# Transposes of the second image pair's input in four PSUM banks, four of twelve groups issued around the variance products

### What is the reference?

```python
x = x + conv_branch(_ln_c(x))            # (4, 32, 32, 384) float32
t = tokens(x);  t = t + ffn(_ln_t(t))

def conv_branch(x, ...):
    xh, z = split(x @ in_proj_w.T)       # 384 -> 192 + 192
    xc = silu(conv3x3_depthwise(xh) + conv_b)
    ...                                  # scan in 4 directions, summed: y
    y = (y - mean(y)) / sqrt(var(y) + 1e-5) * out_norm_g + out_norm_b
    y = y * silu(z)
    return y @ out_proj_w.T
```

### Which lines change?

The groups of transposes rotate through banks 4 to 7 in place of banks 0 and 1, so that a group waits for the copy four groups earlier. For the second pair, TensorE issues groups 0 to 2 ahead of the first variance product, group 3 ahead of the second, and groups 4 to 11 behind both; the wait for the second subtraction of the mean, which read banks 0 and 1, is gone. ScalarE copies groups 0 and 1 behind the first square, 2 behind the second, 3 behind the first square root, 4 to 7 ahead of the first affine step and 8 to 11 ahead of the second; before, it was 0 to 3 ahead of the first affine step, 4 to 7 ahead of the second, and 8 to 11 behind both.

```diff
 def xT_out(p, qs):
-    a.activation(xnT[b][:, k, h * HALF:(h + 1) * HALF], bank[q % 2], ACT.Copy).then_inc(s_xT, 1)
+    a.activation(xnT[b][:, k, h * HALF:(h + 1) * HALF], bank[4 + q % 4], ACT.Copy).then_inc(s_xT, 1)
...
     a.activation(squares[p][:, :, cs], y3[:, :, cs], ACT.Square).then_inc(s_sq, 1)
+    if p + 1 < PAIRS:
+        xT_out(p + 1, (2,) if h else (0, 1))
...
      .then_inc(s_std2, 1)
+    if p + 1 < PAIRS and h == 0:
+        xT_out(p + 1, (3,))
...
     if p + 1 < PAIRS:
-        xT_out(p + 1, range(4 * h, 4 * h + 4))
+        xT_out(p + 1, range(4 * h + 4, 4 * h + 8))
...
 if p + 1 < PAIRS:
-    xT_out(p + 1, range(8, 12))
     front(p + 1)
...
-def rows_of_x(p):
-    for q in range(12):
+def rows_of_x(p, qs):
+    for q in qs:
...
-        if q >= 2:
-            pe.wait_ge(s_xT, p * 12 + q - 1)
+        if q >= 4:
+            pe.wait_ge(s_xT, p * 12 + q - 3)
         for t in range(4):
-            ins = pe.transpose(bank[q % 2][:, t * P:(t + 1) * P],
+            ins = pe.transpose(bank[4 + q % 4][:, t * P:(t + 1) * P],
...
 for h in range(2):
+    if p + 1 < PAIRS:
+        rows_of_x(p + 1, (3,) if h else (0, 1, 2))
     pe.wait_ge(s_sq, 2 * p + h + 1)
...
 if p + 1 < PAIRS:
-    pe.wait_ge(s_yc, 2 * p + 2)
-    rows_of_x(p + 1)
+    rows_of_x(p + 1, range(4, 12))
     in_projection(p + 1)
```

More of the change, by code:

```diff
@@ L1172, in _ @@
                 if p == 0:
-                    rows_of_x(0)
+                    rows_of_x(0, range(12))
                     in_projection(0)
```

### What did one profiled run look like?

The page is one execution under the profiler, slowest core; times in us unless marked ns, Lnnn a source line. Parts: engine busy times, 40 slices in busy tenths (PEclk is TensorE's granted clock), DMA queues, the critical chain, the costliest instruction groups (busy, mean ns, idle before and its releaser), DMA issues.

```text
span 1866.1 us, 18341 instructions
## 1 busy us (share of the span) xinstructions
PE 1544.8 (83%) x5333; PEld 790.5 (42%) x5334; DVE 1459.0 (78%) x1564; ACT 1080.2 (58%) x1959; POOL 1309.5 (70%) x498
## 2 busy tenths in 40 slices
PE   5956887887888888995787788888788959999997
PEld 2433343333343334453343333344344645555554
DVE  5679999998999997847999999999997752233222
ACT  3877777876777754557777787777775311111110
POOL 1568999998999981416899999999997121222222
PEclk9988999998999998987799999999999969999999
DMA  3293435436434321129443543443433570111110
GB/s 122 79 323 136 132 102 180 136 99 212 133 98 147 106 80 61 52 94 326 138 135 97 177 139 98 139 142 103 132 114 102 205 263 31 47 47 43 47 51 18
DMA packets 107235, 228.00 MB, mean 122 GB/s; under 512 B 18222, under 2 KB 31057, under 8 KB 103312
## 3 DMA queue, kind: packets, MB, share of 16 engines
q1 hardware_dynamic: 102160, 213.02, 34.4%
q0 software_dynamic: 4992, 14.01, 2.4%
HBM read 183.93 MB, written 44.40 MB: 122 GB/s over the span
## 4 chain that ended last, share of the span: by engine, by line
PE 32%; DVE 24%; POOL 22%; issue 15%; ACT 3%; DMA 2%; SPq 2%; POOLq 0%; DVEq 0%; ACTq 0%
POOL arena L479 19%; DVE arena L937 15%; PE psum L1412 10%; PE psum L1431 5%; PE psum L1154 3%; DVE arena L913 3%; PE psum L1254 2%; POOL arena L464 2%; PE psum L1334 1%; DMA arena<-bc_dram 1%; SPq L346 1%; PE psum L1353 1%; PE psum L1227 1%; DVE arena L895 1%; PE psum L1280 1%
## 5 line engine op out<-in xcount | busy, mean ns | idle before, releaser
L479 POOL TENSOR_TENSOR arena<-arena 128x1536 f32<-128x1536 f32 x256 | 875.2, 3453 | 28.0 <-ACT arena L715 21.8
L1254 PE MATMUL psum<-arena,ident 128*128 128x512 f32 x1536 | 737.2, 615 | 80.7 <-POOL arena L479 80.6
L937 DVE TENSOR_TENSOR_SCAN arena<-psum,arena 128x512 f32<-128x512 f32 x528 | 614.5, 1228 | 0.0
L706 ACT ACTIVATE psum<-arena 128x512 f32<-128x512 f32 x528 | 364.2, 690 | 271.7 <-DVE arena L937 255.0
L1254 PEld LDWEIGHTS psum<-arena,ident 128*128 128x128 f32 x1536 | 280.1, 196 | 389.2 <-issue 249.9
L937 DVE TENSOR_TENSOR_SCAN arena<-arena,psum 128x512 f32<-128x512 f32 x240 | 288.3, 1237 | 17.5 <-PE psum L1280 12.1
L1280 PE MATMUL psum<-ident,arena 128*128 128x128 f32 x960 | 154.8, 289 | 144.4 <-DVE arena L937 144.4
L1280 PEld LDWEIGHTS psum<-ident,arena 128*128 128x128 f32 x960 | 118.4, 147 | 276.8 <-issue 140.2
L683 ACT ACTIVATE arena<-arena 128x192 f32<-128x192 f32 x640 | 234.6, 440 | 0.0
L464 POOL TENSOR_TENSOR arena<-arena 128x1536 f32<-128x1536 f32 x64 | 220.6, 3447 | 3.7 <-issue 3.7
L913 DVE TENSOR_TENSOR arena<-psum,arena 128x1536 f32<-128x1536 f32 x112 | 193.9, 1731 | 27.1 <-ACT psum L691 17.4
(11 more groups left out here) (163 smaller groups left out, 1516.9 us busy)
## 6 DMA issues: line engine op xcount, KB each, us to landing
arena<-bc_dram SPq DMA_DIRECT2D x864, 128.0 KB, 3.0
step_dram<-arena SPq DMA_DIRECT2D x16, 1536.0 KB, 9.3
arena<-step_dram SPq DMA_DIRECT2D x32, 768.0 KB, 7.8
arena<-in_x SPq DMA_DIRECT2D x8, 1536.0 KB, 9.2
arena<-in_w SPq DMA_DIRECT2D x6, 1876.0 KB, 11.0
t_dram<-arena SPq DMA_DIRECT2D x16, 386.0 KB, 3.8
arena<-in_w SPq DMA_DIRECT2D x4, 1536.0 KB, 12.9
z_dram<-arena SPq DMA_DIRECT2D x2, 1536.0 KB, 5.2
```

The lines of the kernel that those rows point to most:

```text
L479: g.tensor_tensor(x, x, Cs[c % C_RING][:, None, :].to_broadcast([P, CG, HALF]), ALU.mult)\
L706: a.activation(dA[e % 2], steps[g % 2][0][:, j, :], ACT.Exp, scale=A[:, KORDER[kk], j, n:n + 1]).then_inc(s_dA, 1)
L937: v.tensor_tensor_scan(x, decay, given, 0.0 if first else state[:, n, j:j + 1], ALU.mult, ALU.add).then_inc(s_scan, 1)
L1254: ins = pe.matmul(bank[j], ident[:, :], X3[c % RING][:, j, :], start=False, stop=(n == NS - 1), skip_group_check=True)
```

### What were the times without the change?

| | |
|---|---|
| median of 3 runs | 1870.88 us |
| the profiled execution's own time, its span | 1867.9 us, 1866.1 us |
| TensorE (PE) busy | 1544.8 us, 83% |
| VectorE (DVE) busy | 1459.0 us, 78% |
| GpSimd (POOL) busy | 1309.5 us, 70% |
| ScalarE (ACT) busy | 1080.2 us, 58% |
| mean granted TensorE clock | 0.942 of full speed |

### Faster or slower?

New time over old: 0.9945, so faster.

The changed kernel took 1861.16 us (median of 6 runs, 1858.70 to 1864.09) beside 1870.74 us before (6 runs). The ratio is 0.9945 with a 95% interval of 0.9927 to 0.9963; on the 1870.88 us that the forecast started from, that is 1860.6 us.

The account below looks back on a forecast made before the run. One chain was taken as the bound: the second pair's transposes and copies of x, then its in-projection and output projection. Starting the in-projection 5.5 us earlier, reaching the end nearly whole, gave 1865.0 us, range 1861.0 to 1869.5.

Parts of the forecast that it names:

- 5.5 us at the second pair's in-projection: TensorE's in-projection of the second pair was to start at about 727 in place of 732.50, some 5.5 us earlier.
- everything behind is a chain of the same work: Behind the second pair's in-projection, the 5.5 us were to reach the kernel's end nearly whole, giving 1865.0 us.
- the first square root 0.3 us late: On ScalarE, three copies of 0.54 us each between squares and first square root were to delay it about 0.3 us.
- the first affine at 722.4: ScalarE's first affine, at 721.83 before, was to start near 722.4 behind copies 4 to 7 and take 2.22 us.
- The clearing of the padded image: Its end, 734.14 before, was to stay near 734.5; the projection's first eviction waits for it.
- the convolution: It started at 740.18 after 7.00 us of idling and was to come forward some 4.5 us, the output projection following.
- As slow a start as before: TensorE idles about 3 us ahead of the projection, so about as slow a start; 1 to 2 us more if the clock holds.
- The route to a slower kernel: Clock stays at 1.2 GHz for some 22 us of the projection, costing 11 us: about 1877 us; chance of slower 0.05.

### Why was the prediction right in direction and wrong in size?

**Main cause of the outcome: the new order, above all that of ScalarE's copies, starts the second pair's in-projection 6.45 us earlier, of which some 6.0 us reach that pair's first scan, and the four banks start the first pair's in-projection about 1.8 us earlier and its first scan 2.9 us.** From the start of TensorE's product for the means to the second pair's in-projection it was 26.30 us before and 19.86 after, within 0.03 us in the two traces of the kernel before and the five of the changed one. With the change in the second pair alone the kernel took 5.6 us less (plus or minus 1.5, 22 runs); with four banks in the first pair alone 1.7 us less (1.5, 24 runs); whole, 9.6 us less (1.2, 38 runs). What the two parts leave, 2.3 us, is within its bound of 2.4.

- *The step that failed: the sum had one pair only.* The prediction counted 5.5 us at the second pair's in-projection and carried them to the end because "everything behind is a chain of the same work" (its 1865.0 us is 5.9 less than 1870.88, so 0.4 more than the sum gives). It put the first pair at nothing, without a word on it. But the rotation over four banks stands in a function that the first pair calls as well. There, with two banks, TensorE idled 4.27 us behind two groups until ScalarE's first copy. With four it transposes two groups more in that time. The in-projection starts 20.8 us behind VectorE's first statistics on average, where it was 22.6, and the first scan 132.7 us, where it was 135.6. This term was missing. By the traces it is the larger part of the miss (2.9 of some 4 us); by the times alone it is barely clear of zero, but the whole change takes 4.0 us less than the change in the second pair alone (plus or minus 1.8).
- *A term mis-sized: 5.5 us were 6.45 at the in-projection.* The prediction put the first square root 0.3 us late behind three copies and the first affine at 722.4. The three groups of transposes fit the hole behind the means (1.47 us, from 711.27), the square root was not late, the copies took 0.51 us each, and the affine started at 721.66: 15.6 us behind the product for the means, as before. The step held in kind: the in-projection starts behind that affine and four more copies. Of the 0.95 us that were missed here about half reached the first scan (6.0 us against 5.5).
- *Right in kind: the clearing and the convolution.* The clearing of the padded image was to stay near 734.5 and ended at 733.96; the convolution was to come forward 4.5 us and came forward 5.06, which is 4.87 behind the product for the means. So not all of the 6.45 us arrive there: ScalarE's first eviction (the copy of the projection's result out of PSUM into the padded image) now waits 4.93 us for the clearing, and the convolution starts 29.1 us behind the product for the means in all five traces of the changed kernel. With 30 small matmuls of unused result ahead of the in-projection, which put its start off by 3 us (to 22.84 us), the convolution started at 29.1 us too. From the product for the means to the second pair's first scan it is 174.7 to 176.9 us in the five traces after and 181.1 and 181.5 in the two before.
- *Right: the clock.* "As slow a start as before" was forecast, with 1 to 2 us more if it holds. The first 3.4 us of the in-projection ran at a granted clock of 0.51 before, the first 3.1 us after at 0.50. With 12 such matmuls in the hole ahead of it, the stretch in which TensorE idles, the clock stayed at 1.00, and the way to the output projection took 31.8 us in place of 33.4: 1.6 us, and up to 2.9 us in other traces of the same kernel. Nothing of that shows in the kernel's time (0.9948 and 0.9959 of before): the second half of the output projection then waited 0.88 us for the eviction behind the convolution. The route to a slower kernel, a clock that stays low for 22 us, did not come.
- *Not seen: which part of the change does the work.* The forecast's sum hung the gain on the whole change. With four banks and the copies moved, but all transposes behind the variance, the in-projection starts 1.1 us later than with the change, and yet the output projection starts no later (52.8 us behind the product for the means; 53.1 to 54.6 with the change), the convolution starts 29.25 us behind it (29.1 with the change), and the time is 0.9944 of before (0.9924 to 0.9963; with the change 0.9945). The four groups that are transposed early are worth nothing that these runs can show.
- *The range.* Its lower end, 1861.0 us, was cut for one mechanism. Every trace of the same kernel differs by some us in stages that the change does not touch, and a gain of 0.3% needs more room than that.

In seven traces TensorE idled 3.64 us ahead of the second pair's in-projection. The granted clock fell from 1.00 to 0.50 somewhere between 2.1 us into that hole and its end, and the way from the in-projection to the output projection took 33.3 to 34.7 us. Here are the hole and the 4.5 us behind it in the changed kernel's third trace, where the clock fell early:

```profile
722.04:725.68 3.64, 0.00 (x1) 0.00 (x1) 3.61 (x2) 3.58 (x7) 2.53 (x2) 0.86 0.00 0
725.68:730.18 4.50, 4.50 (x12) 1.42 (x14) 4.41 (x5) 2.22 (x3) 2.56 (x2) 0.50 0.00 0
```

The Trainium skill, page "TensorE: Matmul & The Clock Gate", section "Part 1: The HAM clock gate (the "warmup" mystery)", says that the array's clock is throttled by default, that activity releases it, and that the place of the transition varies between runs of one kernel. The traces agree on the last two: the in-projection itself ran at 0.50 for its first 2.9 to 5.8 us and at 1.00 behind that, and the place of the fall moved between traces of the same kernel.

### What carries over to other kernels?

When a change sits in a helper, list all its callers before adding up: here the caller that the change was not meant for brought some 2 to 3 us of nearly 10. Look for the last entry of the chain in front of the bound stage and move that one; here it was the last copies, which stood behind two affines on ScalarE. Of the 6.45 us at the in-projection the order of the copies was worth 4.05, more banks and earlier transposes 2.4 together. Once a stage's start is freed, see what holds its end: with all eight later copies ahead of the first affine it started 2.4 us earlier still, and these were lost to the clearing and the convolution. When one kernel's time moves between series of runs (here by 4 us), compare a small gain with the kernel before in the same series.

### What did the runs show that had not been expected?

- TensorE can start earlier and be through no earlier. With four groups transposed ahead of the variance the in-projection started 1.1 us earlier, behind a hole of 3.64 us in place of 3.31. In all seven traces with the longer hole the clock fell in it and cost 1.4 to 2.9 us on the way to the output projection; in the one trace with the shorter hole it did not.
- The same kernel can take two lengths in its last stages. Busy time by stretch of the whole change, first trace (1497.53 us is 30 us behind the start of the second output projection):

```profile
1497.53:1503.53 6.00, 5.17 (x36) 5.08 (x36) 1.98 (x7) 2.11 (x6) 0.00 (x0) 0.75 0.98 383
...
1527.53:1535.53 8.00, 5.24 (x31) 3.84 (x31) 1.06 (x3) 2.20 (x3) 4.02 (x4) 0.98 0.37 99
```

and the same two stretches of its second trace:

```profile
1494.66:1500.66 6.00, 5.30 (x27) 5.21 (x27) 1.97 (x7) 1.63 (x5) 0.00 (x0) 0.50 1.02 346
...
1524.66:1532.66 8.00, 6.15 (x41) 5.72 (x39) 2.00 (x9) 0.49 (x1) 4.02 (x4) 0.71 0.31 75
```

  The granted clock is 0.75 and 0.98 in one, 0.50 and 0.71 in the other. From the second output projection to the first expert tile the first takes 66.07 us and the second 68.17; the tiles behind take 326.20 and 327.47. That is 3.4 us of scatter that no edit made. That the clock is its cause is not shown; the two go together in these traces.
- Work on GpSimd stretches work on VectorE. In the kernel with all eight later copies ahead of the first affine the gating products of both ran at once, and two of VectorE's took 3.34 us in place of 1.39. The Trainium skill, page "SBUF — State Buffer", section "SBUF: two separate sides", says that the two engines share one pair of ports under an exclusive lock, so that an operation of VectorE with two inputs in SBUF and one of GpSimd that reads SBUF block each other, the later one until the first is through. The gating products are of these kinds, and the numbers fit that in kind: GpSimd's four took 7.41 us in that kernel, and 2.58 and 3.30 us in pairs with the whole change. The runs do not show the lock itself.
